# Turning tokens, read-outs and keys without transposing transfers in a gated-slot attention layer

## The edit

- Tokens and read-outs are turned by VectorE, which transposes 32x32 blocks inside 32 partitions. For this the tokens come in from a second input `xp`, permuted so that a quarter of the partitions holds a quarter of the features; weight rows and the mixing vectors are taken in a matching order, and the statistics of a token are put together from four parts.
- A read-out is first saved to DRAM, then gathered by four transfers into that arrangement, then turned.
- Keys are turned by TensorE, twice eight 128x128 blocks a stage, and copied out of PSUM by ScalarE. The first and the last two read-outs are turned by TensorE too.
- In the first two stages the dense order is now q, k, v, r, kf, vf, wo with the attention between values and receptance; some weights are loaded in halves; the halving of `wvt` by VectorE becomes a scale of `kf`'s relu.

```diff
+            def save_out(c):
                 j = c % 2
                 w.wait_ge(S["v_osc"], 4 * c + 4)
-                w.wait_ge(S["t_wo"], 2 * (c - 1))
-                ...
-                e.dma_start_transpose(out=oT[j][:].rearrange("p (i t) -> p i t", i=8), in_=o_bf[j][:]
-                                      ).then_inc(S["d_oT%d" % j], 16)
+                w.wait_ge(S["d_oq%d" % j], 64 * (c // 2 - 1))
+                e.dma_start(out=o_d[j], in_=o_bf[j][:]).then_inc(S["d_os%d" % j], 16)
+
+            def out_by_quarter(c):
+                s, j = c // 2 + 1, c % 2
+                w.wait_ge(S["d_os%d" % j], 16 * (s - 1))
+                w.wait_ge(S["v_oT"], c - 2)
+                ...
+                for n in range(4):
+                    e.dma_start(out=oq_of(s)[32 * n:32 * n + 32, j * 1024:(j + 1) * 1024].rearrange(
+                        "t (g f) -> t g f", g=4), in_=o_d[j].rearrange(
+                        "(g t) (n f) -> n t g f", g=4, n=4)[n]).then_inc(S["d_oq%d" % j], 16)
...
             # SyncE, steady stages
-            for s in range(1, NS):
-                keys_by_token(s)
-                out_by_feature(2 * s - 2)
-                out_by_feature(2 * s - 1)
-                if s < NS - 1:
-                    tokens_by_feature(2 * s + 2)
-                    tokens_by_feature(2 * s + 3)
+            for s in range(2, NS):
+                save_out(2 * s - 2)
+                save_out(2 * s - 1)
+                out_by_quarter(2 * s - 2)
+                out_by_quarter(2 * s - 1)
+                last_gates(s)
...
             # VectorE
+            def tokens_by_feature(c):
+                ...
+                e.transpose(out=blocks(xnT3[s % 2][:, :, 16 + j * 128:144 + j * 128]),
+                            in_=xn_bf[:, j * 1024:(j + 1) * 1024].rearrange("p (g i a) -> p g i a", g=4, i=8)
+                            ).then_inc(S["v_xT"], 1)
+
+            def out_by_feature(c):
+                s, j = c // 2 + 1, c % 2
+                w.wait_ge(S["d_oq%d" % j], 64 * (s - 1))
+                w.wait_ge(S["t_wo"], 2 * (c - 1))
+                e.transpose(out=blocks(oT[j][:].rearrange("p (i t) -> p i t", i=8)),
+                            in_=oq_of(s)[:, j * 1024:(j + 1) * 1024].rearrange("p (g a i) -> p g i a", g=4, i=8)
+                            ).then_inc(S["v_oT"], 1)
...
                 normalize_out(c0 - 1)
                 mask_a(c1)
+                out_by_feature(c0 - 2)
                 slots(s)
+                out_by_feature(c0 - 1)
                 add_attention(c0 - 2, 0)
...
+                tokens_by_feature(c0 + 2)
                 gated_ffn(s, 0)
                 mask_b(c0)
                 key_decay(c0)
                 gated_ffn(s, 1)
+                tokens_by_feature(c0 + 3)
...
             # TensorE, steady stages
-                for g in range(4):
-                    r(s, g)
+                r(s, 0)
+                keys_by_token(s, 0)
+                r(s, 1)
+                r(s, 2)
+                keys_by_token(s, 1)
+                r(s, 3)
                 gates(s)
                 scores(c0)
```

More of the change, by code:

```diff
@@ L15 @@
 SCALE = 0.0625
+ROOT_HALF = 0.5 ** 0.5
 SEMS = (
[L21 to L23 removed]
+    "d_id", "d_const", "d_x0", "d_x1", "d_y0", "d_y1", "d_F0", "d_F1", "d_F2", "d_F3", "d_out0", "d_out1",
+    "d_row", "d_lbc", "d_letc", "d_os0", "d_os1", "d_oq0", "d_oq1",
+    "d_wq0", "d_wq1", "d_wk0", "d_wk1", "d_wrt0", "d_wrt1", "d_wf", "d_wv0", "d_wv1", "d_wkt", "d_wvt0", "d_wvt1", "d_wo",
     "v_seq",
+    "v_xT",
+    "v_oT",
     "v_init",
@@ L44 @@
     "v_max",
-    "v_wvt",
     "v_vf",
@@ L62, in dense_order @@
 def dense_order(ns):
[L65 to L68, removed]
+    order = []
+    for kind in ("q", "k"):
+        order += [(kind, g) for g in (0, 1, 4, 5, 2, 3, 6, 7)]
+    for kind in ("v", "r"):
+        order += [(kind, g) for g in (0, 2, 4, 6, 1, 3, 5, 7)]
     order += [("kf", g) for g in range(4)]
-    order += [("v", 7)]
-    order += [("vf", g) for g in range(4)]
-    order += [("kf", 4 + g) for g in range(4)]
+    order += [("vf", g) for g in (0, 2, 1, 3)]
+    for kind in ("kf", "vf"):
+        order += [(kind, 4 + g) for g in range(4)]
     order += [("wo", g) for g in range(4)]
-    order += [("vf", 4 + g) for g in range(4)]
     for s in range(2, ns - 1):
@@ L180, in build_program @@
         oT = [sb("oT0", [128, 1024], BF16), sb("oT1", [128, 1024], BF16)]
[L181 to L184, removed]
+        bst = sb("bst", [128, 48], F32)
+        mv = sb("mv", [128, 16], F32)
+        negm = sb("negm", [128, 8], F32)
+        lnr = sb("lnr", [128, 8], F32)
         rs = sb("rs", [128, 8], F32)
@@ L212, in build_program @@
         t_e1 = o_bf[1][:].bitcast(F32)
+        xk_second = F_sb[0][:].bitcast(BF16)
+        x_third = xr[:].bitcast(F32)
         def q_cols(s, a, n):
@@ L225, in x_of @@
                 return t_r[:, c % 2 * 1024:c % 2 * 1024 + 1024]
-            return F_sb[c % 2][:] if c // 2 == 2 else xb[c % 2][:]
+            if c // 2 == 2:
+                return F_sb[1][:] if c % 2 else x_third
+            return xb[c % 2][:]
         def wait_x(w, s, j):
@@ L246, in xk_of, with oq_of, blocks, by_tile @@
         def xk_of(s):
-            return xr if s == 1 else xk
+            return xk_second if s == 1 else xk
         def rms_before(s):
             return s + (s > 0)
+        def oq_of(s):
+            return xr if s < NS - 1 else xn_bf
+        def blocks(tile):
+            return tile.rearrange("p i (g t) -> p g i t", g=4)
+        def by_tile(tile):
+            return tile.rearrange("p (a i) -> p i a", i=8)
         def bank_of(kind, i):
@@ L262, in load_x @@
                 s, j = c // 2, c % 2
-                if s == 2:
-                    w.wait_ge(S["t_lg"], 2 * j)
+                if c == 4:
+                    w.wait_ge(S["d_wvt0"], 16)
+                    w.wait_ge(S["t_r"], 8)
+                if c == 5:
+                    w.wait_ge(S["d_wvt1"], 16)
+                    w.wait_ge(S["t_lg"], 2)
                 if s > 2:
@@ L313, in _ @@
             load_x(3)
[L315 to L319, removed]
-            last_gates(0)
-            load_x(4)
-            load_x(5)
-            for s in range(1, NS):
-                keys_by_token(s)
-                out_by_feature(2 * s - 2)
-                out_by_feature(2 * s - 1)
-                if s < NS - 1:
-                    tokens_by_feature(2 * s + 2)
-                    tokens_by_feature(2 * s + 3)
-                if 1 < s < NS - 2:
+            last_gates(0)
+            last_gates(1)
+            for c in (4, 5):
+                load_x(c)
+            for c in (0, 1):
+                store(c)
+            for c in (6, 7):
+                load_x(c)
+            for s in range(2, NS):
[4 more added lines that the diff above has]
+                last_gates(s)
+                if s < NS - 2:
                     load_x(2 * s + 4)
                     load_x(2 * s + 5)
-                last_gates(s)
                 store(2 * s - 2)
                 store(2 * s - 1)
[L337 to L341, removed]
             store(2 * NS - 2)
@@ L350, in _, with rows @@
             w = Waits(e)
+            def rows(nm):
+                if nm == "wvt":
+                    return w_d[nm].rearrange("(i p) c -> p i c", p=128)
+                return w_d[nm].rearrange("(p i) c -> p i c", p=128)
             def load_w(nm):
-                e.dma_start(out=w_sb[nm][:].rearrange("p (i c) -> p i c", i=8),
-                            in_=w_d[nm].rearrange("(i p) c -> p i c", p=128)).then_inc(S["d_" + nm], 16)
+                e.dma_start(out=w_sb[nm][:].rearrange("p (i c) -> p i c", i=8), in_=rows(nm)).then_inc(S["d_" + nm], 16)
             def normalize(s):
@@ L365, in normalize @@
                     wait_x(w, s, j)
-                    e.tensor_scalar(out=xn_bf[:, j * 1024:(j + 1) * 1024], in0=x_of(2 * s + j),
-                                    scalar1=negm[:, j:j + 1], scalar2=lnr[:, j:j + 1],
-                                    op0=ALU.add, op1=ALU.mult).then_inc(S["g_xn"], 1)
+                    for g in range(4):
+                        o = j * 1024 + g * 256
+                        m = e.tensor_scalar(out=xn_bf[:, o:o + 256], in0=x_of(2 * s + j)[:, g * 256:g * 256 + 256],
+                                            scalar1=negm[:, 4 * j + g:4 * j + g + 1],
+                                            scalar2=lnr[:, 4 * j + g:4 * j + g + 1],
+                                            op0=ALU.add, op1=ALU.mult)
+                    m.then_inc(S["g_xn"], 1)
             def square(s, g):
@@ L386, in load_half @@
                 e.dma_start(out=w_sb[nm][:].rearrange("p (i c) -> p i c", i=8)[:, :, half],
-                            in_=w_d[nm].rearrange("(i p) c -> p i c", p=128)[:, :, half]
+                            in_=rows(nm)[:, :, half]
                             ).then_inc(S["d_%s%d" % (nm, h2)], 16)
@@ L392, in _ @@
             normalize(0)
```

(318 more changed lines are left out.)

153 lines of the change are left out of this document (54 added, 99 removed).

## The program it belongs to

```python
xn = layernorm(x)                                  # over 1024 features
q, k, v = silu(xn @ Wq), silu(xn @ Wk), xn @ Wv    # 4 heads of 256
f = log_sigmoid(xn @ Wf) / 8;  s = 1 - exp(f)      # 64 slots a head
# for each token t and head:
hk = hk * exp(f) + outer(k_t, s_t)
p  = softmax((q_t / 16) @ hk)
hv = hv * exp(f)[:, None] + outer(s_t, v_t)
o_t = p @ hv
o = o * rsqrt(mean(o * o) + 1e-5) * g_norm_w       # over the 256 of a head
attn = o @ Wo
prev = xn of the token before
xr = mu_r * xn + (1 - mu_r) * prev;  xk = mu_k * xn + (1 - mu_k) * prev
ffn = sigmoid(xr @ W_r.T) * (square(relu(xk @ W_k.T)) @ W_v.T)
out = x + attn + ffn
```

## Where the time went without the edit

| what | value |
|---|---|
| time, median of 3 runs | 966.04 us (965.84 to 967.32) |
| the profiled execution: its own time | 964.65 us |
| its span, slowest core | 963.0 us |
| TensorE busy | 921.6 us (96%) |
| VectorE, ScalarE, GpSimd busy | 581.7, 398.8, 149.9 us |
| TensorE busy from 400 to 544 us, of 144 us | 143.83 us |
| TensorE's waits for `oT` transfers, all | 9.5 us in 3 waits, the last of them 1.88 us in the last stage |
| TensorE's wait for the halved `wvt` | 3.6 us |
| one issue on SyncE's queue (chain of waits, 2.45 us) | 0.43 us |
| mean granted TensorE clock, all 8 cores | 0.987 to 0.994 |

### Its profile

The page is one execution under the profiler, slowest core; times in us unless marked ns, Lnnn a source line. Parts: engine busy times, 40 slices in busy tenths (PEclk is TensorE's granted clock), DMA queues, the critical chain, the costliest instruction groups (busy, mean ns, idle before and its releaser), DMA issues.

```text
span 963.0 us, 19912 instructions; the slowest of 8 cores (956.9 to 963.0 us)
## 1 busy us (share of the span) xinstructions
PE 921.6 (96%) x6916; PEld 612.0 (64%) x6916; DVE 581.7 (60%) x1295; ACT 398.8 (41%) x859; POOL 149.9 (16%) x142
## 2 busy tenths in 40 slices
PE   2899769999999999999999999999999999999997
PEld 1666446667675766767576676756657675666763
DVE  3612577556584765658476465846657575665763
ACT  1345323535254452534436253443624344352642
POOL 2201220120202111020211202021120201112010
PEclk9899889999999999999999999999999999999999
DMA  9999945251535425252441536244143523413334
GB/s 172 155 165 163 167 80 143 60 136 37 143 59 93 102 46 140 47 144 45 110 100 37 138 59 141 47 97 113 35 133 66 142 46 80 129 34 89 67 69 118
DMA packets 130530, 95.01 MB, mean 99 GB/s; under 512 B 105584, under 2 KB 110960, under 8 KB 130432
## 3 DMA queue, kind: packets, MB, share of 16 engines
q1 hardware_dynamic: 115424, 61.76, 25.7%
q0 software_dynamic: 15008, 31.98, 21.1%
HBM read 68.53 MB, written 16.81 MB: 89 GB/s over the span
## 4 chain that ended last, share of the span: by engine, by line
PE 85%; DMA 6%; issue 5%; DVE 2%; POOL 1%; SPq 0%; DVEq 0%; ACT 0%; POOLq 0%; ACTq 0%
PE pD L439 42%; PE pD L427 31%; DMA wvt_sb<-wvt 3%; PE pL L493 3%; DMA t_r<-x 2%; PE pO L608 2%; PE pO L611 1%; PE pA L517 1%; PE pO L567 1%; DMA oT<-o_bf 1%; PE pL L545 1%; PE pA L592 1%; PE pO L560 1%; PE pT L579 1%; DVE o_bf L925 1%
## 5 line engine op out<-in xcount | busy, mean ns | idle before, releaser
L439 PE MATMUL pD<-wo_sb,oT 128*128 128x512 bf16 x512 | 120.2, 389 | 9.7 <-DMA oT<-o_bf 9.5
L427 PE MATMUL pD<-xnT,wq_sb 128*128 128x256 bf16 x1024 | 123.8, 279 | 5.9 <-DMA wq_sb<-wq 4.6
L439 PE MATMUL pD<-wvt_sb,kact 128*128 128x512 bf16 x512 | 119.7, 383 | 3.6 <-DVE wvt_sb L1039 3.6
L427 PE MATMUL pD<-xnT,wk_sb 128*128 128x256 bf16 x1024 | 116.9, 273 | 0.0
L427 PEld LDWEIGHTS pD<-xnT,wq_sb 128*128 128x128 bf16 x1024 | 101.9, 100 | 23.0 <-issue 6.4
L439 PE MATMUL pD<-wv_sb,xnT 128*128 128x512 bf16 x512 | 115.4, 379 | 0.0
L427 PE MATMUL pD<-xk,wkt_sb 128*128 128x256 bf16 x960 | 112.2, 273 | 0.0
L427 PEld LDWEIGHTS pD<-xnT,wk_sb 128*128 128x128 bf16 x1024 | 100.1, 98 | 11.6
L439 PE MATMUL pD<-wrt_sb,xr 128*128 128x512 bf16 x480 | 106.4, 379 | 0.0
L375 POOL TENSOR_TENSOR kact<-krelu 128x512 bf16<-128x512 bf16 x64 | 67.0, 1047 | 210.0 <-ACT krelu L1272 210.0
L427 PEld LDWEIGHTS pD<-xk,wkt_sb 128*128 128x128 bf16 x960 | 91.5, 98 | 12.8 <-issue 3.0
(11 more groups left out here) (140 smaller groups left out, 1189.1 us busy)
## 6 DMA issues: line engine op xcount, KB each, us to landing
F<-x POOLq DMA_DIRECT2D x30, 512.0 KB, 6.1
out<-F SPq DMA_DIRECT2D x30, 512.0 KB, 4.8
xb<-x SPq DMA_DIRECT2D x28, 512.0 KB, 5.5
lbc<-lamrow SPq DMA_DIRECT2D x16, 256.0 KB, 3.8
wq_sb<-wq POOLq DMA_DIRECT2D x2, 1024.0 KB, 22.1
wk_sb<-wk POOLq DMA_DIRECT2D x1, 2048.0 KB, 27.1
wrt_sb<-wrt POOLq DMA_DIRECT2D x1, 2048.0 KB, 25.3
wv_sb<-wv POOLq DMA_DIRECT2D x1, 2048.0 KB, 31.7
```

The costliest lines, as they stand in the source:

```text
L427: m = e.matmul(out=bank[:, t2 * 256:(t2 + 1) * 256], lhsT=wt[:, d * 1024 + (2 * g + t2) * 128:d * 1024 + (2 * g + t2) * 128 + 128], rhs=sr ...
L439: m = e.matmul(out=bank[:], lhsT=src(d), rhs=wt[:, d * 1024 + h2 * 512:d * 1024 + h2 * 512 + 512], start=(d == 0), stop=(d == 7))
```

## Measured

Change in run time: +13.3%.

The changed kernel took 1094.47 us (median of 4 runs, 1092.31 to 1095.77) against 965.94 us: a ratio of 1.1326 (95% interval 1.1302 to 1.1351), 128.5 us slower.

The account below looks back on a forecast made before the run. TensorE was taken to bound the steady stages; 966 + 13 (keys) - 17 (opening and last stage's wait) + 85 (read-out waits and half-speed stretches in thirteen stages) = 1047 us. Predicted 1045 us, range 990 to 1080 us.

Parts of the forecast that it names:

- The read-outs' road: Steady stages, output projection: gather queued behind the second chunk's save, read-outs ready near 477.5 us, TensorE waiting about 5 us.
- The half-speed stretch: Steady stages, products behind the read-out wait: TensorE at half speed costs 1 to 3 us more each stage.
- Keys: TensorE, all 15 stages: eight 128x128 key transposes, about 0.45 us start to start, twice a stage, add about 13 us.
- The opening: First stages: new order removes most waits for halved weights and turned read-outs; about 17 us back, last stage's wait included.
- The last stage: End of the kernel: its 1.9 us wait goes away, counted within the 17 us gained back.

## Review

### Why the direction was right and the size was not

**The main cause.** The change is slower because each steady stage's output projection waits for a read-out that now takes a longer road: normalization, save to DRAM, gather, turn on VectorE. TensorE waits 4.8 us in each of 13 stages (62.8 us in all on the slowest core; 65 us, or 5.0 a stage, on the mean of the eight), and the sixteen products behind each wait run partly at the lower clock, which costs 2.3 us more (5.89 us instead of 3.62). With the read-outs turned by transposing transfers again, and everything else of the change kept, the kernel took 991.4 us instead of 1094.5, and the waits were gone. With all transfers and turns kept, but the turn not waiting for the gather, it took 1025 us (six of its eight cores spanned 1001 to 1010 us), with a wait of 1.25 us a stage. So of the 8.2 us that a steady stage lost, the key transposes make 0.9, the turn on VectorE 1.35, and the time of save and gather, in the order of their queue, the other 5.9 or so.

**The read-outs' road: right.** The prediction said that the first chunk's gather stands in the queue behind the second chunk's save, and that read-outs are ready 6 us after the second chunk's normalization (its own terms add up to 6.45). Measured: from its end at 525.2 us to the first output product 6.3 us. Two sizes in it were off and nearly cancelled: the gather landed in 2.0 us, not 3 or more, and VectorE's turn took 2.0 us, not 1.2. (A token turn of the same size takes 1.24 us. It reads its tile in order, the read-outs' turn with a step of 8 elements; that this makes the difference was not tested.) The order in the queue is a part, not all: with the gather ahead of the second save the time was 1062.8 to 1070.3 us, since save and gather still follow one another. One transposing transfer landed in 3.2 us; save and gather take 2.0 and 2.1 us, plus four issues, one behind another. The Trainium skill's page "DMA: Bandwidth & Descriptors" (Anatomy of one DMA) gives a fixed cost of about 2.0 us a transfer and a term for the bytes, fitted on GpSimd's path. An estimate by this fit is 2.6 us for the save (256 KB) and 2.15 us for one gather (64 KB): the 2.1 us here, from SyncE, agrees, and the save's 2.0 us is shorter than the fit.

**The half-speed stretch: right in its range, low in the sum.** The prediction put it at 1 to 3 us behind a wait of about 5, and its sum took 6.5 us for both; they cost 7.3 us (8.2 us a stage less the keys' 0.9), 5.0 of waiting and 2.3 at the lower clock on the mean of the cores. Behind the 4.7 us wait the granted clock averaged 0.61 over the next 5.9 us; behind a wait of 1.3 us it stayed at 1.00. With the gather ahead of the second save, one core waited 3.2 us on the mean and its stage was 4.7 us over that without waits, 1.5 more than the wait. So in these runs the longer waits cost about one and a half times their length, the short ones little more than once. The Trainium skill's page "TensorE: Matmul & The Clock Gate" (Part 1) tells of two states, 1.2 and 2.4 GHz, with the slow one the default that activity releases. The rows agree: 1.00 ahead of the wait, 0.61 on the mean behind it, 1.00 again behind the output projection.

**Keys: right.** Forecast 13 us for 15 stages; a stage without the long road is 0.9 us over before, 11.7 us in 13.

**The opening: the step that failed.** The forecast took the old waits away and asked for nothing in return: 17 us back, with 1.9 of them in the last stage. The old waits did go, but the opening was 11.2 us longer. On the means of the eight cores it falls into two parts.

Ahead of TensorE's first product on the second stage's tokens 7.2 us were lost (it came at 37.3 instead of 30.1 us): 4.2 of them because those tokens landed later (at 25.9 instead of 21.8 us, issued 2.9 us later), the other 3 behind the landing, in statistics from four parts, eight normalizing pieces instead of two, and turns on VectorE. The prediction had taken the statistics as hidden; in the steady stages they were, here not.

From that product to stage 2 it took 137.3 us instead of 133.3: new waits stand where the old ones were. The attention's decay row goes to DRAM and back in two transfers. These went out under the weight loads in both kernels, at 85 to 91 us before and 81 to 85 us after, and on the slowest cores took 9.4 and 18.3 us before, 15.7 and 29.8 us after (4.0 us is the median of the broadcast over the kernel). Before, TensorE came to these attention products only at 109 us, after other dense work, and nothing waited for the row; with the attention moved ahead it was there at 88.6 us, and stood 10.8 us, and 7.05 us at the next place. (The mask that the first of these waits names does not read the row. It stands on VectorE behind the decay of the key state, which does, and which the attention's next products need 1.7 us later.) With the last three weights held back this part took 127.1 us, the kernel 1078.0 to 1083.1 us, and the whole opening was as long as before. So about 7 us of the 26 between forecast and measurement lie ahead of the second stage's tokens, about 10 are the decay row's, and the remaining 9 were not separated.

**The last stage: missed.** Forecast 1.9 us shorter; it was 9.3 us longer. There VectorE itself waits for the gathers (4.4 us in two waits on the slowest core) and brings the softmax late; the timeline of TensorE, kernel after:

```profile
1051.07 0.27 PE L616 MATMUL pT<-identb_sb,Pt 128*128 128x128 bf16 x2 [3.93 <-DVE Pt L923]
```

With transposing transfers for the read-outs the last stage is 2.9 us over before, so about 6.4 us of it belong to the same road.

**The sum.** Forecast 13 - 17 + 85 = 81 us. Measured: 106.6 us in 13 steady stages (keys 11.7, waits 65, lower clock about 30), 11 in the opening, 9 in the last stage. Of the 47 us that were missing, about 26 are the opening's, 11 the last stage's and 10 the steady stages'.

### What to carry to other kernels

Before a step is split into transfers that follow one another, write down when its result is needed and add up issues, landings and turns from the last input to it; a busy engine with no slack pays the whole excess, and pays more once the gap is long enough to lower TensorE's clock. On one issuing queue, put what is needed first ahead of what is only saved, even where both seem ready together. When work is moved forward in a stretch that loads weights, the small transfers it depends on lose the slack that hid them, and must be costed at their landing under load.

### What the runs showed of the hardware

- VectorE's block transpose of a 128x1024 bf16 tile took 1.24 us with the tokens' layout (read in order) and 2.0 us with the read-outs' layout (read with a step of 8 elements).
- A 256 KB broadcast took 15.7 us, and a 2 KB load 29.8 us, while weight loads from GpSimd's queue took 98.8% of the DMA engines' time (kernel after, slowest core); in the kernel before, under loads too, they took 9.4 and 18.3 us, and with three loads held back the first took 6.4 us on one core.
- A wait of 1.3 us left the granted clock at 1.00; one of 4.7 us brought it to a mean of 0.61 over the 5.9 us behind it.
